# Layer 1 of an interaction tower: the last group of products in high and low parts too

**Profile.** One profiled execution on the slowest core, in us unless ns is written; L12 is line 12 of the kernel. 1 busy time (PEld: TensorE's weight loads), 2 busy tenths in 40 slices (PEclk: granted clock), 3 DMA queues, 4 the chain that ended last, 5 costly groups with the idle time before them and its releaser, 6 DMA issues.

```text
span 1271.2 us, 20974 instructions
## 1 busy us (share of the span) xinstructions
PE 1242.5 (98%) x5536; PEld 945.1 (74%) x5536; DVE 1049.8 (83%) x2970; ACT 893.5 (70%) x2869; POOL 994.5 (78%) x843
## 2 busy tenths in 40 slices
PE   2999999999999999999999999999999999999999
PEld 1676777777787777777777777777778777787777
DVE  4888888888858888999957899898885889879973
ACT  4676777777747777777846778777764777668872
POOL 7878898888848888888856898888885888856640
PEclk9999999999999999999999999999999999999999
DMA  6423632223320233333212332222232022332000
GB/s 183 99 64 85 161 74 49 60 68 72 71 70 7 68 71 72 72 72 72 61 17 67 72 72 62 43 54 63 68 72 70 18 60 68 72 70 54 4 1 1
DMA packets 130303, 81.37 MB, mean 64 GB/s; under 512 B 91255, under 2 KB 98935, under 8 KB 130056
## 3 DMA queue, kind: packets, MB, share of 16 engines
q1 hardware_dynamic: 119794, 77.27, 24.9%
q0 software_dynamic: 10240, 2.64, 2.1%
q10 hardware_dynamic: 150, 0.12, 0.0%
HBM read 73.42 MB, written 3.94 MB: 61 GB/s over the span
## 4 chain that ended last, share of the span: by engine, by line
PE 93%; POOL 2%; DMA 2%; DVE 2%; issue 1%; SPq 0%; ACT 0%; DVEq 0%; POOLq 0%
PE y_dve L573 12%; PE y_act L573 11%; PE y_dve L574 11%; PE y_dve L575 11%; PE y_act L574 11%; PE y_act L575 11%; PE x_ps L552 11%; PE g_ps L604 6%; PE g_ps L590 3%; POOL e L463 2%; PE x_ps L548 1%; PE x_ps L547 1%; PE x_ps L549 1%; DMA rotated<-e_rows 1%; PE x_ps L590 1%
## 5 line engine op out<-in xcount | busy, mean ns | idle before, releaser
L714 ACT ACTIVATE scaled<-y_act,ec 128x128 f32<-128x128 f32 x2556 | 729.4, 374 | 330.3 <-PE y_act L575 326.4
L873 DVE SCALAR_TENSOR_TENSOR partial<-y_dve,ec,partial 128x128 f32<-128x128 f32 x2544 | 698.1, 339 | 176.6 <-PE y_dve L575 160.3
L503 POOL TENSOR_TENSOR partial<-partial,scaled 128x512 f32<-128x512 f32 x383 | 515.3, 1345 | 95.5 <-ACT scaled L714 67.0
L463 POOL DMA_INDIRECT e<-in_table,ids_all x320 | 309.4, 967 | 56.8 <-issue 22.9
L573 PE MATMUL y_dve<-k1h,x1h 128*128 128x512 f32 x641 | 302.0, 471 | 1.2 <-DVE x1l L840 1.0
L573 PE MATMUL y_act<-k1h,x1h 128*128 128x512 f32 x639 | 284.2, 445 | 1.2 <-issue 1.2
L574 PE MATMUL y_dve<-k1l,x1h 128*128 128x512 f32 x641 | 251.0, 392 | 0.0
L575 PE MATMUL y_dve<-k1h,x1l 128*128 128x512 f32 x641 | 250.2, 390 | 0.0
L574 PE MATMUL y_act<-k1l,x1h 128*128 128x512 f32 x639 | 249.8, 391 | 0.0
L575 PE MATMUL y_act<-k1h,x1l 128*128 128x512 f32 x639 | 249.1, 390 | 0.0
L503 POOL TENSOR_TENSOR partial<-scaled 128x512 f32<-128x512 f32 x128 | 166.4, 1300 | 78.2 <-ACT scaled L714 72.3
(11 more groups left out here) (136 smaller groups left out, 787.3 us busy)
## 6 DMA issues: line engine op xcount, KB each, us to landing
rotated<-e_rows SPq DMA_DIRECT2D x93, 560.0 KB
rotated<-e_rows SPq DMA_DIRECT2D x93, 80.0 KB
e<-in_table,ids_all POOLq DMA_INDIRECT x320, 2.9
ebd<-ec SPq DMA_DIRECT2D x256, 10.0 KB
G<-in_k_t SPq DMA_DIRECT2D x5, 512.0 KB, 5.6
k<-in_k_t SPq DMA_DIRECT2D x1, 2560.0 KB, 16.8
e_rows<-e SPq DMA_DIRECT2D x31, 80.0 KB, 2.4
e_rows<-e SPq DMA_DIRECT2D x31, 40.0 KB, 2.5
```

Source lines behind the costliest of these rows:

```text
L463: pool.indirect_dma_start(e[n % 3][:, g * D:(g + 1) * D], None, table, bass.IndirectOffsetOnAxis(ap=ids_all[:, n, g:g + 1], axis=0))\
L503: nc.gpsimd.tensor_tensor(into, first, scaled[:, i % RING, :], ALU.add).then_inc(sum_step, 1)
L714: ins = nc.scalar.activation(scaled[:, i % RING, k * P:(k + 1) * P], y_act[i % YA][:, k * P:(k + 1) * P], ACT.Copy, scale=ec[n % 4][:, j, ...
L873: nc.vector.scalar_tensor_tensor(out=into, in0=y_dve[i % YD][:, k * P:(k + 1) * P], scalar=ec[n % 4][:, j, m:m + 1], in1=into if c else su ...
```

**Timings so far.**

| | before |
|---|---|
| median of 3 executions | 1274.47 us (1274.32 to 1277.93) |
| the profiled execution's own time | 1273.2 us |
| its span in the trace | 1271.2 us |
| TensorE matmul busy | 1242.5 us, 98% |
| TensorE weight load busy | 945.1 us, 74% |
| VectorE busy | 1049.8 us, 83% |
| ScalarE busy | 893.5 us, 70% |
| GpSimd busy | 994.5 us, 78% |
| granted TensorE clock | 1.00 of full speed |

**Computes.**

```python
e = jnp.stack([tbl_0[ids[:, 0]], ..., tbl_39[ids[:, 39]]], axis=1)   # (1024, 40, 16)
x = e
outputs = []
for k in (k0, k1, k2):                     # (128, 40, 40), (128, 128, 40), (128, 128, 40)
    x = jnp.einsum('bhd,bmd,ohm->bod', x, e, k)
    outputs.append(jnp.sum(x, axis=-1))
h = jnp.concatenate([jnp.concatenate(outputs, axis=1), dense_ctx], axis=1)
h = jnp.maximum(h @ W_top1 + b_top1, 0.0)
h = jnp.maximum(h @ W_top2 + b_top2, 0.0)
y = h @ W_top3
```

**Patch.** Group 6, the last one, is multiplied in three parts too, in each unit from quad 5 on. `rows_high` has one group more, is filled in two steps (groups 0 and 1 at place -9, group 6 at place 6), and VectorE makes the low parts in two steps (places -6 and 8), group 6's over its products as groups 0 and 1's are. The low parts of the weights, `k0l`, are laid over `k0s` itself, so that the whole weights of groups 0, 1 and 6 are gone once they are made; for that the split of the weights moves from block 4 to block 14, behind the last unit that takes the whole ones. The number of groups in `rows_high` and `k0h` goes from 2 to 3.

```diff
--- before.py
+++ after.py
@@ -52,7 +52,9 @@
 HALF_PARTS = (0, 2, 4, 7)
 
 
-SPLIT_FROM, SPLIT_GROUPS = 5, PAIRS[0][1]
+SPLIT_FROM, SPLIT_PAIRS = 5, (PAIRS[0], PAIRS[3])
+SPLIT_PLACE = {g: k for k, g in enumerate(g for first, end in SPLIT_PAIRS for g in range(first, end))}
+SPLIT_GROUPS = len(SPLIT_PLACE)
 
 
 NA = [5] * BLOCKS
@@ -105,7 +107,7 @@
 
 
 FRONT = {"first": (-14,), "pair": (-12, -1, 2, 5), "layer1": (1, 3, 5, 7, 8, 10, 11), "scalars": (17,),
-         "ec": (17,), "x1_high": (12,), "x1_low": (13,), "z1": (14,), "rows_high": (-9,), "rows_low": (-6,)}
+         "ec": (17,), "x1_high": (12,), "x1_low": (13,), "z1": (14,), "rows_high": (-9, 6), "rows_low": (-6, 8)}
 FRONT_OF_2 = {"first": (1,), "pair": (3, 6, 9, 11), "layer1": (9, 11, 13, 15, 17, 19, 20), "scalars": (4,),
               "ec": (5,), "x1_high": (21,), "x1_low": (22,), "z1": (23,)}
 FRONT_OF_3 = {"first": (-8,), "pair": (-6, -2, 2, 6), "layer1": (1, 3, 5, 7, 8, 10, 11), "scalars": (-3,),
@@ -191,9 +193,9 @@
         rotated = [rotated_even, rotated_odd]
         rows_low = [late_low, rotated_late]
         rows_high = sb("rows_high", [GP, SPLIT_GROUPS, QC], F32R)
-        k0s = sb("k0s", [GP, GROUPS, P])
+
+        k0s, k0l = shared("k0s", [GP, GROUPS, P])
         k0h = sb("k0h", [GP, SPLIT_GROUPS, P], F32R)
-        k0l = sb("k0l", [GP, SPLIT_GROUPS, P], F32R)
         x1h = [sb(f"x1h{i}", [P, QC], F32R) for i in range(2)]
         x1l = [sb(f"x1l{i}", [P, QC], F32R) for i in range(2)]
         ec = [sb(f"ec{i}", [P, JB, M]) for i in range(4)]
@@ -541,16 +543,18 @@
                     grams = grams_before(place("layer1", 0, v))
                     if grams:
                         pe.wait_ge(g_out, grams)
-                if n >= SPLIT_FROM and g < SPLIT_GROUPS:
+                start, stop = g == 0, g == GROUPS - 1
+                if n >= SPLIT_FROM and g in SPLIT_PLACE:
+                    k = SPLIT_PLACE[g]
                     pe.wait_ge(k0l_ready, 1)
-                    pe.wait_ge(rows_low_ready, n - SPLIT_FROM + 1)
-                    nc.tensor.matmul(x1_ps[:], k0h[:, g, :], rows_high[:, g, :], start=(g == 0), stop=False)
-                    nc.tensor.matmul(x1_ps[:], k0l[:, g, :], rows_high[:, g, :], start=False, stop=False)
-                    nc.tensor.matmul(x1_ps[:], k0h[:, g, :], rows_low[n % 2][0:GP, g, :], start=False, stop=False)\
+                    pe.wait_ge(rows_low_ready, len(SPLIT_PAIRS) * (n - SPLIT_FROM) + (1 if g < PAIRS[0][1] else 2))
+                    nc.tensor.matmul(x1_ps[:], k0h[:, k, :], rows_high[:, k, :], start=start, stop=False)
+                    nc.tensor.matmul(x1_ps[:], k0l[:, g, :], rows_high[:, k, :], start=False, stop=False)
+                    nc.tensor.matmul(x1_ps[:], k0h[:, k, :], rows_low[n % 2][0:GP, g, :], start=False, stop=stop)\
                         .then_inc(l1_step, 1)
                     return
                 nc.tensor.matmul(x1_ps[:, at:at + cols], k0s[:, g, :], rotated[n % 2][0:GP, g, at:at + cols],
-                                 start=(g == 0), stop=(g == GROUPS - 1)).then_inc(l1_step, 1)
+                                 start=start, stop=stop).then_inc(l1_step, 1)
 
             def layer2(kind, b, c, met=set()):
                 n, j, v = b // JB, b % JB, UNIT_OF_BLOCK[b]
@@ -678,11 +682,13 @@
                     act.wait_ge(pair_ready, len(PAIRS) * v)
                 nc.scalar.copy(f_ps[0:GP, 0:cols], rotated[n % 2][0:GP, FIRST, at:at + cols]).then_inc(first_copied, 1)
 
-            def take_rows(v):
-                n, at, cols = UNITS[v]
-                act.wait_ge(pair_ready, len(PAIRS) * v + 1)
-                act.wait_ge(l1_step, GROUPS * (v - 1) + SPLIT_GROUPS)
-                nc.scalar.copy(rows_high[:], rotated[n % 2][0:GP, 0:SPLIT_GROUPS, :]).then_inc(rows_high_ready, 1)
+            def take_rows(v, i):
+                n, at, cols = UNITS[v]
+                first, end = SPLIT_PAIRS[i]
+                act.wait_ge(pair_ready, len(PAIRS) * v + PAIRS.index(SPLIT_PAIRS[i]) + 1)
+                act.wait_ge(l1_step, GROUPS * (v - 1) + end)
+                into = rows_high[:, SPLIT_PLACE[first]:SPLIT_PLACE[end - 1] + 1, :]
+                nc.scalar.copy(into, rotated[n % 2][0:GP, first:end, :]).then_inc(rows_high_ready, 1)
 
             def take_scalars(v):
                 n, at, cols = UNITS[v]
@@ -783,10 +789,12 @@
                         elif name == "x1_high":
                             take_x1(v)
                         elif name == "rows_high":
-                            take_rows(v)
-                    if (b, u) == (4, 0):
+                            take_rows(v, i)
+                    if (b, u) == (14, 4):
                         act.wait_ge(k0_ready, 1)
-                        nc.scalar.copy(k0h[:], k0s[:, 0:SPLIT_GROUPS, :]).then_inc(k0h_ready, 1)
+                        for first, end in SPLIT_PAIRS:
+                            last = nc.scalar.copy(k0h[:, SPLIT_PLACE[first]:SPLIT_PLACE[end - 1] + 1, :], k0s[:, first:end, :])
+                        last.then_inc(k0h_ready, 1)
                     if (b, u) in HIGHS_AT:
                         split(HIGHS_AT[b, u])
             def take_layer(done):
@@ -840,11 +848,13 @@
                 nc.vector.tensor_tensor(x1l[n % 2][:, at:at + cols], x1_ps[:, at:at + cols],
                                         x1h[n % 2][:, at:at + cols].bitcast(F32), ALU.subtract).then_inc(x1l_ready, 1)
 
-            def take_rows(v):
-                n, at, cols = UNITS[v]
-                dve.wait_ge(rows_high_ready, n - SPLIT_FROM + 1)
-                nc.vector.tensor_tensor(rows_low[n % 2][0:GP, 0:SPLIT_GROUPS, :], rotated[n % 2][0:GP, 0:SPLIT_GROUPS, :],
-                                        rows_high[:].bitcast(F32), ALU.subtract).then_inc(rows_low_ready, 1)
+            def take_rows(v, i):
+                n, at, cols = UNITS[v]
+                first, end = SPLIT_PAIRS[i]
+                dve.wait_ge(rows_high_ready, len(SPLIT_PAIRS) * (n - SPLIT_FROM) + i + 1)
+                nc.vector.tensor_tensor(rows_low[n % 2][0:GP, first:end, :], rotated[n % 2][0:GP, first:end, :],
+                                        rows_high[:, SPLIT_PLACE[first]:SPLIT_PLACE[end - 1] + 1, :].bitcast(F32),
+                                        ALU.subtract).then_inc(rows_low_ready, 1)
 
             def take_z1(v):
                 n, at, cols = UNITS[v]
@@ -928,11 +938,15 @@
                         elif name == "z1":
                             take_z1(v)
                         elif name == "rows_low":
-                            take_rows(v)
-                    if (b, u) == (4, 4):
+                            take_rows(v, i)
+                    if (b, u) == (14, 9):
                         dve.wait_ge(k0h_ready, 1)
-                        nc.vector.tensor_tensor(k0l[:], k0s[:, 0:SPLIT_GROUPS, :], k0h[:].bitcast(F32), ALU.subtract)\
-                            .then_inc(k0l_ready, 1)
+                        dve.wait_ge(l1_step, GROUPS * (SPLIT_FROM + 1))
+                        for first, end in SPLIT_PAIRS:
+                            rows = slice(SPLIT_PLACE[first], SPLIT_PLACE[end - 1] + 1)
+                            last = nc.vector.tensor_tensor(k0l[:, first:end, :], k0s[:, first:end, :], k0h[:, rows, :].bitcast(F32),
+                                                           ALU.subtract)
+                        last.then_inc(k0l_ready, 1)
                     if (b, u) in LOWS_AT:
                         split(LOWS_AT[b, u])
             merge(BLOCKS - 1)
```

**Predicted.** TensorE, busy for 98% of the span, was taken as the bound. 1274.5 - 4.6 + about 0.4 us for late chunks = 1270.3 us; predicted 1270.2 us, range 1268.0 to 1273.2 us.

**After the run.**

| | before | after |
|---|---|---|
| median | 1274.88 us (16 executions, 1273.93 to 1280.18) | 1272.38 us (16 executions, 1271.15 to 1275.83) |
| the profiled execution's own time | 1273.2 us | 1274.18 us |
| its span | 1271.2 us | 1272.5 us |
| TensorE matmul busy | 1242.5 us | 1240.1 us |
| VectorE busy | 1049.8 us | 1070.2 us |

What follows compares the result with a forecast made beforehand.

Steps and rivals of the forecast that it cites:

- Layer 1's last group is 0.17 us cheaper on TensorE, 27 times, 4.6 us: On TensorE, one more group in parts in each of 27 units saves 0.17 us each, 4.6 us in all.
- The extra work of ScalarE and VectorE is hidden, up to 0.4 us: Per unit, ScalarE's 0.54 and VectorE's 0.67 us more hide almost wholly in idle time; late chunks cost about 0.4 us.
- The split of the weights moves to block 14 and is worth some tenths: The one-time weight split, moved from block 4 to 14 with half as many columns again, is worth some tenths.
- The rival in which a third of the added work shows in each unit: Around the merges, full VectorE delays chunk sums and TensorE: 6 us lost against 4.6 won, 1276 us; slower given 0.05.

**Why the prediction was right in direction and range, and promised too much.**

The prediction put the changed kernel at 1270.2 us (its own sum gives 1270.3), 4.3 us faster, in a range of 1268.0 to 1273.2 us. Measured were 1272.38 us, 2.5 us faster. The gain on TensorE was foreseen; a loss of 2.3 us was not, and that the time still fell inside the range, 0.8 us from its slow end, is due to the range's width and not to the reasoning.

**Layer 1's last group is 0.17 us cheaper on TensorE, 27 times, 4.6 us.** Right. TensorE was busy for 98% of the span, and a group in three float32r matmuls takes 0.69 us where one of whole float32 factors takes 0.86. With the change, 40 chunks of a quad take 35.20 us and not 35.37, in nearly every quad. The Trainium skill's page "FP8 and Floating Point Precision", section "TensorE Precision Notes", counts four passes of the array for true float32; the trace agrees in that the whole group takes 0.86 us, near four times the 0.23 us from one float32r matmul to the next.

**The extra work of ScalarE and VectorE is hidden, up to 0.4 us.** Right, apart from the one split of the weights: VectorE was busy 20.4 us longer, and the trace shows one slip, 0.27 us near 735 us. The margin is thin: with VectorE's subtraction for group 6 done twice in each unit, another 18.9 us of work, the kernel took 1273.66 us, and its chunks fell back by 1.3 us, most of it at two places. The rival in which a third of the added work shows in each unit, 6 us in all, did not happen.

**The split of the weights moves to block 14 and is worth some tenths.** This is the step that failed. It was taken for a matter of some tenths, without a row for its new place and without a term in the sum. It cost 2.3 us: TensorE stood still ahead of 185 and 191 us. With only the split moved, ScalarE's part to slot 8 of block 13 and VectorE's to slot 5 of block 14, both waits were gone and the kernel took 1269.93 us, ratio 0.9967, which is 4.4 us under the kernel before and close to the size that the first step alone gives.

**The main cause of the measured outcome** is thus two terms: 4.7 us won on TensorE by the group in parts (4.4 with the slip), and 2.3 us lost once by a split of 384 columns that should take 0.6 us of VectorE. What made it long was not VectorE's own work there but GpSimd. Subtracting one tile in SBUF from another, its two operations ran 2.43 us, and the first of them, of 2.23 us, ended 0.30 us after a GpSimd sum; with one of the inputs in a bank, at the same place and 0.37 us into the same gather of GpSimd (0.36 us before), the two ran 0.61 us, both waits were gone and the ratio to the kernel before went from 0.9979 to 0.9964 (1271.22 us). The kernel before, with only the move of its own split, had an operation of 2.23 us at that place and lost 0.99 us there in its trace (1275.29 us against 1274.35, ratio 1.0009 with an interval of 1.0000 to 1.0018, so the time alone does not show the loss). The Trainium skill's page "SBUF — State Buffer", sections "Who interferes with whom" and "Summary: rules for kernel authors", states that a VectorE instruction with two SBUF inputs and a GpSimd instruction that reads SBUF exclude each other until the first is finished. The runs agree: 2.43 us with two inputs in SBUF, 0.61 us with one. By the same page of the Trainium skill the one that issues first goes first; here VectorE's operation shows a start 0.62 us before the sum it waited for, so the recorded starts do not bear that out at this place.

**Still open:** why the sum went first. At the roomier place of the split the same operation started 0.36 us into a gather too, with a sum 0.62 us behind its start, and was not stopped (0.42 us). In the kernel before, 24 larger subtractions with both inputs in SBUF had a recorded start 0.4 to 0.9 us ahead of a sum and went first, and the sum waited. No run tells what makes the difference. That the low parts of the rows took 2.87 us once, in the first unit, fits the same cause (they ended 1.10 us after a GpSimd sum, and took 1.44 us with the split moved and 1.22 us with it read from a bank); it was not tested by itself. The single profile pair, in which the changed kernel looks 1.3 us slower, is misleading: its trace lost 3.5 us against the other near 55 us, by a late load of rows and the lower clock behind it.

**What to carry to other kernels.**

A one-time operation has a price that depends on what the other engines do at that moment: when a change moves one, read its new surroundings on every engine as carefully as the term that is multiplied by 27. Where TensorE can run only two or three banks ahead of the engines that empty them, keep operations with both inputs in SBUF away from GpSimd's sums, or take one input from a bank. When two traces are compared, count the same matmuls in both and look for the few places where the distance jumps: that separates a steady gain from single losses, and both from the variation of the start.

**What the runs showed of the hardware.**

- A VectorE subtraction of 120x256 with both inputs in SBUF took 0.42 us at one place and 2.23 us at another, where it ended behind a GpSimd sum. Of 27 subtractions of 120x1024 in the kernel before, most took 1.34 us, starting 1.05 us after a GpSimd sum of 1.29 us did, four took 1.86 us, starting 0.51 us after one, and one took 1.60 us, starting 0.78 us after one: in all these cases they ended 1.1 us after the sum.
- The 93 products of 120x1024 in the kernel before that read one factor from a bank all took 1.20 to 1.22 us, five of them beside a GpSimd sum for 1 us or more.
- It works the other way as well. In the kernel before 24 GpSimd sums took 2.1 us and not 1.3: each started 0.4 to 0.9 us after one of these subtractions did, and ended 1.16 us after the subtraction's end. With the weights read from a bank, two GpSimd sums took 3.96 us together where a subtraction of 1.22 us with both inputs in SBUF fell among them. VectorE's and then GpSimd's timeline at the first of the 24, whose sum is the second of the two:

```profile
182.39 1.32 DVE L846 TENSOR_TENSOR rotated_late<-rotated,rows_high 120x1024 fp32r<-120x1024 f32 x1
```

```profile
181.32 3.54 POOL L503 TENSOR_TENSOR partial<-partial,scaled 128x512 f32<-128x512 f32 x2
```

- A float32 matmul over 512 columns holds TensorE for 0.86 us at the full granted clock, three float32r ones for 0.69 us.
- After TensorE's wait of 2.79 us ahead of 54.6 us in the changed kernel, the granted clock was 0.50 of full speed (1.2 GHz) from 54.2 to 57.4 us, and 1.00 (2.4 GHz) again from 57.6 us. With the weights read from a bank that wait was 3.01 us long, and the clock 0.50 from 54 to 60.6 us. A wait of 1.15 us at the same point (split at the roomier place) and the waits near 185 and 191 us, of under 1 us each, left it at 1.00.
